# Causal mask of the diagonal score blocks: a GpSimd select on the exponentials in place of a TensorE product on the scores

## The edit

In groups 1 to 6 TensorE no longer adds the mask to the diagonal scores. ScalarE takes the exponential of the unmasked scores, and GpSimd then sets the masked part of each leading 128x128 square to zero in place: it keeps an element where query index minus key index is above 0. The values of a diagonal batch wait for the last select of their batch as well as for the exponential. Groups 0 and 7 keep the mask product.

```diff
+DIAGONALS = 3
+CUT_GROUPS = range(1, GROUPS - 1)
...
+        e_cut = signal("exponentials_cut")
...
                     diag = i >= NT * g
                     q0 = 128 * (i - NT * g) if diag else 0
                     w = GT - q0
+                    masked = diag and g not in CUT_GROUPS
                     mm = pe.matmul(bank[:, at:at + w], kst[:, 128 * i:128 * i + 128], qm[:, g % 2, q0:GT],
-                                   start=(at == 0), stop=not diag, skip_group_check=diag)
+                                   start=(at == 0), stop=not masked, skip_group_check=diag)
                     at += w
-                if diag:
+                if masked:
                     n = len(score_units(g)[u])
                     blocks = bank[:, :].rearrange("p (t c) -> p t c", c=128)[:, 0:3 * n - 2:3, :]
                     mm = pe.matmul(blocks, identr[:, :], maskr[:, 1:2, :].broadcast_to([128, n, 128]), start=False,
...
                 pe.wait_ge(e_out.sem, e_out.at(eidx[("exp", g, us[-1])]))
+                diagonal = us[-1] - NT * g
+                if g in CUT_GROUPS and diagonal >= 0:
+                    pe.wait_ge(e_cut.sem, e_cut.at(DIAGONALS * (g - 1) + diagonal))
...
+            def cut(g, u):
+
+                if g not in CUT_GROUPS or u < NT * g:
+                    return
+                n = eidx[("exp", g, u)]
+                pool_e.wait_ge(e_out.sem, e_out.at(n))
+                count = len(score_units(g)[u])
+                blocks = ex[:, n % ESL, :].rearrange("p (t c) -> p t c", c=128)[:, 0:3 * count - 2:3, :]
+                pool_e.affine_select(blocks, blocks, [[0, count], [1, 128]], ALU.is_gt, 0.0, base=0,
+                                     channel_multiplier=-1).then_inc(e_cut.sem, 1)
+
-            stages = {"ready": ready, "forms_x": forms_x, "add_m": add_m,
+            stages = {"ready": ready, "forms_x": forms_x, "add_m": add_m, "exp": cut,
                       "forms_c": forms_c, "gate": gate, "foldq": bias, "stats": stats}
```

## The program it belongs to

```python
q = f @ Wq + bq
k = f @ Wk + bk
v = f @ Wv + bv
dot = jnp.einsum('bnd,bmd->bnm', q, k) / scale
mask = jnp.tril(jnp.ones((N, N), jnp.float32), -1)
dot = dot - (1.0 - mask) * 10000000000.0
dot = dot - jnp.max(dot, axis=-1, keepdims=True)
e = jnp.exp(dot) * mask
probs = e / (jnp.sum(e, axis=-1, keepdims=True) + 1e-10)
atten = jnp.einsum('bnm,bmd->bnd', probs, v)
```

## Where the time went without the edit

| | |
|---|---|
| device time, median of 3 runs | 358.19 us (355.66 to 358.7) |
| the profiled execution: its time, its span on the slowest core | 358.3 us, 356.5 us |
| spans of the 8 cores | 352.8 to 356.5 us |
| TensorE matmuls busy | 331.7 us (93%), 2398 instructions |
| TensorE weight loads busy | 241.0 us (68%) |
| VectorE busy | 249.5 us (70%) |
| ScalarE busy | 188.0 us (53%) |
| GpSimd busy | 100.6 us (28%), 133 instructions |
| mask products on the scores for the exponential (L913) | 24: 16 of 128 columns, 8 of 256 |
| exponentials (L1364) | 136, 74.1 us busy |

### Profiler output for the unedited kernel

How to read it: one execution, slowest core, us unless ns; L and a number is a source line. 1 busy time by engine, 2 the same in 40 slices (tenths; PEclk the granted TensorE clock), 3 DMA queues, 4 the chain that set the end, 5 groups by cost and what they waited for, 6 DMA issues and landing times.

```text
span 356.5 us, 6452 instructions; the slowest of 8 cores (352.8 to 356.5 us)
## 1 busy us (share of the span) xinstructions
PE 331.7 (93%) x2398; PEld 241.0 (68%) x2398; DVE 249.5 (70%) x578; ACT 188.0 (53%) x335; POOL 100.6 (28%) x133
## 2 busy tenths in 40 slices
PE   0998999999999999999999999999999999988994
PEld 0497999899979978876865755555544586764232
DVE  2989977978788578578788789889630369781033
ACT  2468646436345445545555566656789658741001
POOL 6000044659593470321500410110210127500000
PEclk9999999999999999999999999999999999999999
DMA  6820110200000001001000009709800089669803
GB/s 127 251 67 9 37 40 0 94 2 0 3 0 32 0 2 29 2 1 31 1 2 29 2 14 307 301 0 301 319 0 3 4 261 339 263 244 281 303 2 118
DMA packets 8031, 34.03 MB, mean 95 GB/s; under 512 B 1344, under 2 KB 1984, under 8 KB 4800
## 3 DMA queue, kind: packets, MB, share of 16 engines
q1 hardware_dynamic: 8000, 33.62, 29.0%
HBM read 32.57 MB, written 1.05 MB: 94 GB/s over the span
## 4 chain that ended last, share of the span: by engine, by line
PE 61%; DVE 14%; issue 3%; ACT 2%; POOL 1%; DVEq 0%; POOLq 0%; ACTq 0%
PE ps L805 17%; PE ps L937 8%; PE ps L907 7%; PE ps L885 7%; PE ps L1194 4%; DVE mpart L1659 4%; PE ps L1011 3%; PE ps L1024 2%; PE ps L954 2%; PE ps L1213 2%; DVE stat L1792 1%; PE ps L867 1%; PE ps L1174 1%; POOL rs L2004 1%; DVE stat L1714 1%
## 5 line engine op out<-in xcount | busy, mean ns | idle before, releaser
L1364 ACT ACTIVATE ex<-ps 128x512 f32<-128x512 f32 (+1 forms) x136 | 74.1, 584 | 54.0 <-PE ps L907 43.2
L1659 DVE TENSOR_REDUCE mpart<-ps 128x1 f32<-128x512 f32 (+2 forms) x144 | 87.0, 638 | 21.0 <-PE ps L885 18.8
L805 PE MATMUL ps<-cp,w2s 128*128 128x256 f32 (+1 forms) x576 | 89.5, 291 | 0.8 <-DVE cp L1627 0.6
L805 PEld LDWEIGHTS ps<-cp,w2s 128*128 128x128 f32 x576 | 78.7, 189 | 12.3 <-issue 7.8
L885 PE MATMUL ps<-kst,qst 128*128 128x512 f32 (+2 forms) x144 | 55.4, 404 | 0.4 <-DVE qm L1682 0.2
L907 PE MATMUL ps<-qm,kst 128*128 128x512 f32 (+2 forms) x144 | 51.9, 394 | 0.8 <-DVE qm L1682 0.3
L937 PE MATMUL ps<-ex,vs 128*17 128x512 f32 (+2 forms) x288 | 38.2, 562 | 0.2 <-ACT ex L1364 0.2
L885 PEld LDWEIGHTS ps<-kst,qst 128*128 128x128 f32 x144 | 26.5, 189 | 14.1 <-ACT ex L1364 5.3
L907 PEld LDWEIGHTS ps<-qm,kst 128*128 128x128 f32 x144 | 25.9, 188 | 12.6 <-ACT ex L1364 6.9
L805 PE MATMUL ps<-xp,w1s 128*128 128x256 f32 (+1 forms) x252 | 34.4, 287 | 0.0
L805 PEld LDWEIGHTS ps<-xp,w1s 128*128 128x128 f32 x252 | 32.0, 189 | 1.7 <-issue 1.3
(11 more groups left out here) (224 smaller groups left out, 547.5 us busy)
## 6 DMA issues: line engine op xcount, KB each, us to landing
wa<-in_f SPq DMA_DIRECT2D x11, 1024.0 KB, 13.1
late<-in_f SPq DMA_DIRECT2D x6, 1024.0 KB, 15.1
xn<-in_x_nat SPq DMA_DIRECT2D x8, 256.0 KB, 3.3
zt<-in_f SPq DMA_DIRECT2D x2, 1024.0 KB, 6.2
T<-in_f SPq DMA_DIRECT2D x2, 1024.0 KB, 7.1
z<-in_f SPq DMA_DIRECT2D x2, 1024.0 KB, 11.3
xi<-in_x_cm SPq DMA_DIRECT2D x6, 320.0 KB, 2.9
T<-in_w SPq DMA_DIRECT2D x1, 1152.0 KB, 11.1
```

What stands on the lines that cost most here:

```text
L805: mm = pe.matmul(acc[:, a, dst, :], w[:, wi, dy, form, lo:lo + C], x[:, xi_, src, form, :], start=(m == wi == xi_ == 0), stop=(m >= HALF - ...
L1364: act.activation(ex[:, n % ESL, 0:w], ring(("exp", g, u))[:, 0:w], ACT.Exp).then_inc(e_out.sem, 1)
L1659: dve.tensor_reduce(mpart[:, g % 2, r, c:c + 1], ring(st)[:, 0:w], AX.X, ALU.max).then_inc(smax.sem, 1)
```

## On the chip

About level: a run takes 0.48% less time than it did.

The changed kernel took 355.67 us (median of 20 runs), the kernel before 357.96 us (20 runs). The ratio is 0.9952, with a 95% interval of 0.9929 to 0.9974: 1.7 us less, between 0.9 and 2.5. A few runs of 373 to 395 us, which both kernels have, are left out of the ratio.

The account below looks back on a forecast made before the run. TensorE was taken to bound the kernel where the change acts. Of 2.3 us of mask products, 1.3 us removed and 0 added took 358.2 us to 356.9 us, range 354.3 to 359.8.

Parts of the forecast that it names:

- What bounds the stage: Groups 1 to 6: TensorE bounds, with 61% of the chain that ended last, its work following almost without a gap.
- The price of a product: Mask products on TensorE: about 0.11 us for 128 columns, by estimate 0.16 us for 256, 2.3 us in all.
- The part that reaches the end: Of 2.3 us taken off TensorE, 1.3 us counted, since some falls where ScalarE or VectorE releases TensorE.
- The select's duration: 18 selects on GpSimd: at most 0.47 us for one block, 0.94 us for two, 11 us in all.
- The slack: Group 5, last diagonal exponential to its values: 2.85 us hide the select; groups 1 to 4 should leave more room.
- Nothing else waits for the select: Groups 1 to 6: no consumer other than the values waits for the select; 0 us added.
- The way to the slower side: Groups 5 and 6: three 2.5 us selects outlast the slack by some 2 us, 362 us; slower by over 1%: 0.11.

## Review

### Why the prediction was right

The kernel became faster by 0.48% (1.7 us, interval 0.9 to 2.5); 0.4% (1.3 us) was forecast. The main cause is TensorE's time: it bounds groups 1 to 6, and 18 small mask products were taken from it. Doubling those products in the kernel before cost 1.55 us. Giving TensorE the same 18 products at another place, where no exponential of their unit waits for them, took back 1.41 of 1.67 us (counted from the first exponential to the last copy); the rest is accounted for by moved products that stand in front of a wait for ScalarE. Putting the products back where they were and keeping the selects gave the time of the kernel before, within some hundredths of a microsecond. Leaving the selects out as well gained nothing more on six of the eight cores. The distances below are those inside one core, from ScalarE's copy of one group's attention sums to its copy of the next; from the copy of group 0 to the last one they went from 172.07 to 170.36 us.

**What bounds the stage.** TensorE was taken to bound it, with the products one behind the other. That was fully right in groups 2 and 3, which gained 0.41 and 0.42 us, the price of three products. Groups 1, 4, 5 and 6 gained 0.30, 0.30, 0.13 and 0.17 us: there TensorE waits for another engine behind one or two of the products.

**The price of a product.** The forecast had 0.11 us for one of 128 columns and 0.16 us for one of 256, and 2.3 us in all. These sizes were right. The third product of group 2, timeline of TensorE, core 0, kernel before:

```profile
144.55 0.28 PE L907 MATMUL ps<-qm,kst 128*128 128x256 f32 x1
144.66 0.22 PE L913 MATMUL ps<-maskr,identr 128*128 128x128 f32 x1
144.72 1.10 PE L1024 MATMUL ps<-zr 128*128 128x128 f32 x8
145.67 0.60 PE L1011 MATMUL ps<-con,zr 128*128 128x128 f32 x4
```

and the changed kernel:

```profile
143.80 0.28 PE L911 MATMUL ps<-qm,kst 128*128 128x256 f32 x1
143.92 1.05 PE L1031 MATMUL ps<-zr 128*128 128x128 f32 x8
144.81 0.60 PE L1018 MATMUL ps<-con,zr 128*128 128x128 f32 x4
```

From the first line to the last 1.12 us became 1.01: 0.11 us. In the same way the first product of group 2 is worth 0.12 us (138.81 to 139.98 before, 138.37 to 139.42 after) and the wide one 0.16 (140.69 to 141.18 and 140.12 to 140.45). Together that is 0.39 us, and six groups at that price give 2.3 us.

**The part that reaches the end.** This is the term of the sum that was mis-sized: 1.3 of 2.3 us was a judgement, not worked out from rows, and 1.7 us arrived. That the two are close enough for the forecast to hold is in part luck. The reason given for the loss, places where ScalarE or VectorE releases TensorE, was right. In group 1 the third product is lost: the transposes behind it start in the changed kernel at 116.20, right after ScalarE's normalised tokens, which are done at 116.15. In group 4 a wait for an exponential, ahead of the second diagonal unit, grew from 0.27 to 0.36 us. In group 6 a wait for VectorE grew from 0.49 to 0.57 us, and the values behind the wide product now wait for an exponential. Most is lost in group 5. Timeline of TensorE, end of group 5, core 0, kernel before:

```profile
224.40 0.40 PE L907 MATMUL ps<-qm,kst 128*128 128x512 f32 x1
...
224.98 0.40 PE L907 MATMUL ps<-qm,kst 128*128 128x384 f32 x2
...
225.74 1.05 PE L937 MATMUL ps<-ex,vs 128*17 128x512 f32 x8 [0.19 <-ACT ex L1364]
```

and the changed kernel:

```profile
222.83 0.39 PE L911 MATMUL ps<-qm,kst 128*128 128x512 f32 x1
...
223.28 0.39 PE L911 MATMUL ps<-qm,kst 128*128 128x384 f32 x2
...
224.17 1.05 PE L944 MATMUL ps<-ex,vs 128*17 128x512 f32 x8 [0.49 <-ACT ex L1371]
```

The third line of each is a batch of values, and it waits for the same exponential of ScalarE. From the first line to the second 0.58 us became 0.45, but from the first to the third it is 1.34 us in both: the wait grew from 0.19 to 0.49 us and took up the first two products. Only the third one, which stands behind it, was gained: from the third diagonal score to the product behind the transposes 1.11 us (227.45 to 228.56) became 1.01 (225.88 to 226.89).

**The select's duration.** Bounds of 0.47 us for one block and 0.94 us for two were given, taken from a two-input operation; the select took 0.29 and 0.41 us, 5.9 us in all where up to 11 was allowed.

**The slack.** The forecast took 2.85 us of slack between the last diagonal exponential and its values from group 5, and expected more in groups 1 to 4; it did not look at group 6. In group 5 the slack is there: the last select of the changed kernel ends at 226.65 + 0.29 = 226.94 us on core 0 and the values begin at 229.36. In group 6 little of it is left. Timeline, end of group 6, core 3, changed kernel:

```profile
253.16 1.27 POOL L1977 TENSOR_TENSOR xn<-xn,b3s 128x512 f32<-128x512 f32 x1
253.21 0.38 ACT L1371 ACTIVATE ex<-ps 128x256 f32<-128x256 f32 x1 [0.48 <-PE ps L911]
...
254.39 0.29 POOL L2005 TENSOR_SCALAR_AFFINE_SELECT ex<-ex 128x128 f32<-128x128 f32 x1
...
254.90 1.03 PE L944 MATMUL ps<-ex,vs 128*17 128x512 f32 x8
```

The exponential ends at 253.59, but GpSimd is adding a bias until 254.43 and does the select only then. It ends at 254.68, and the values begin at 254.90: 0.22 us are left. A select at the forecast's bound of 0.47 us would have ended at 254.86, with 0.04 us left. The conclusion that the select is hidden was right, but the slack was read in one group only, and without the queue of GpSimd: here the exponential ended 1.31 us before the values, and 0.22 us of that were left behind the select.

**Nothing else waits for the select.** This missed: no other instruction waits for it by a semaphore, but a VectorE operation beside it was held up on two of eight cores, 0.43 us in place of 0.15, which cost them about 0.27 us in group 1. In whole runs it does not show: with neither product nor select the ratio to the kernel before was 0.9957 (0.9922 to 0.9993), against 0.9952 with the selects.

The way to the slower side, selects of 2.5 us that outlast their slack, did not come about: they took 0.29 to 0.41 us.

### What to carry to other kernels

On an engine that bounds a stage, price a small product by the distance between the starts of its neighbours with and without it: 0.10 to 0.12 us for 128 columns and 0.16 to 0.18 for 256 here, where the busy column had 0.22 and 0.33. A product in front of a wait for another engine can be worth nothing, as a longer wait takes its time up. So look behind each one for such a wait, group by group, before a share is put on the sum. Work moved to an idle engine in program order inherits its queue, so take the slack in every group, behind what that engine does just then.

### What the runs showed of the hardware

A GpSimd select on SBUF can hold up a VectorE operation that has started just before it: a 128x4 operation with two tensors in SBUF as inputs took 0.43 us in place of 0.15, and ended with a select of 0.41 us. It happened on 2 of 8 cores with starts 0.01 us apart on all of them; where the difference comes from is open. With the mask products put back on TensorE and the selects kept, the select started 0.28 us ahead of that operation (114.31 and 114.59 us on core 0), which then took 0.15 us. The Trainium skill's page "GPSIMD Engine Reference", section "Key points", says that GpSimd shares its SBUF interfaces with VectorE and contends with VectorE instructions that have two SBUF inputs. The traces of cores 3 and 4 agree, with 0.28 us for one collision; on the other six cores the two ran side by side at 0.15 and 0.42 us, so such a pair does not always collide.

Otherwise the chip repeats itself closely: the distance between the copy of group 0 and the last one differs by at most 0.08 us between the 8 cores of the kernel before, while the times of its whole runs, the long ones left out, go from 355.3 to 358.7 us. Most of that comes with one core or two that are late: in the profile of the kernel before, the copy of group 0 starts at 103.0 to 103.6 us on six cores and at 106.3 and 106.7 us on the other two. What makes a core late is open.
